# Past attention: who sums the fourth step of the softmax denominators, VectorE or TensorE

### What is the reference?

```python
rq = _split_heads(_lin(output, Wrq, brq))
rk = _split_heads(_lin(past_states, Wrk, brk))
rv = _split_heads(_lin(past_states, Wrv, brv))
rscores = jnp.einsum('bhsd,pbhtd->pbhst', rq, rk) * SCALE
rattn = jax.nn.softmax(rscores, axis=-1)
rctx = jnp.einsum('pbhst,pbhtd->pbhsd', rattn, rv)
recursive_output = _merge_heads(rctx).mean(axis=0)
```

### What was edited?

In odd groups (the second, fourth, sixth and eighth) VectorE adds the exponentials of the fourth step too, a third addition of 128x2048, and `sums` multiplies only the finished sum with ones: eight matmuls instead of sixteen. Even groups stay as they were. ScalarE's wait for a ring tile of an odd group's fourth step is for the addition instead of for the denominators.

```diff
     def adds_through(step):
-        return (STEPS - 2) * (step // STEPS) + min(max(1, step % STEPS), STEPS - 2)
+        group, c = divmod(step, STEPS)
+        return sum(adds_in(n) for n in range(group)) + min(max(1, c), adds_in(group))
+
+    def adds_in(group):
+        return STEPS - 1 if group % 2 else STEPS - 2
...
                 if s >= RING_EX:
-                    if (s - RING_EX) % STEPS == STEPS - 1:
-                        act.wait_ge(S["den"], (s - RING_EX) // STEPS + 1)
+                    group, c = divmod(s - RING_EX, STEPS)
+                    if c > adds_in(group):
+                        act.wait_ge(S["den"], group + 1)
                     else:
                         act.wait_ge(S["added"], adds_through(s - RING_EX))
...
                 if g:
                     take(g - 1)
-                for c in range(1, STEPS - 1):
+                for c in range(1, adds_in(g) + 1):
                     add(STEPS * g + c)
...
             def sums(g):
 
-                pe.wait_ge(S["added"], (STEPS - 2) * (g + 1))
-                last_step = ex[:, (STEPS * g + STEPS - 1) % RING_EX]
-                for n, part in enumerate((dens[g % 2], last_step)):
+                pe.wait_ge(S["added"], adds_through(STEPS * g + STEPS - 1))
+                parts = [dens[g % 2]]
+                parts += [ex[:, (STEPS * g + c) % RING_EX] for c in range(adds_in(g) + 1, STEPS)]
+                for n, part in enumerate(parts):
                     for k in range(2):
                         for j in range(HG):
                             last = pe.matmul(den_ps[HD * j:HD * (j + 1)], ones[:, 0:HD], part[:, j, k],
```

### What did one profiled run look like?

One profiled execution on the slowest core, in us unless ns is written; L12 is line 12 of the kernel. 1 busy time (PEld: TensorE's weight loads), 2 busy tenths in 40 slices (PEclk: granted clock), 3 DMA queues, 4 the chain that ended last, 5 costly groups with the idle time before them and its releaser, 6 DMA issues. The chain is left out here.

```text
span 1462.8 us, 39104 instructions
## 1 busy us (share of the span) xinstructions
PE 1310.2 (90%) x15512; PEld 693.5 (47%) x15512; DVE 1070.1 (73%) x510; ACT 1019.3 (70%) x1444; POOL 22.9 (2%) x20
## 2 busy tenths in 40 slices
PE   4999999999998899999999999499999986599996
PEld 3555555555554455555555554254464552344443
DVE  3999999999999899999999999523523674411101
ACT  2999999999999899999999999011202770132221
POOL 2000000000000000000000000001100000000000
PEclk8999999999999999999999999799999998699998
DMA  6444444444444444445444443040003001989960
GB/s 242 148 147 137 156 151 147 137 153 153 142 143 148 118 152 147 136 154 153 141 144 150 151 140 115 2 166 29 30 0 113 4 2 63 346 333 396 396 253 16
DMA packets 101234, 214.06 MB, mean 146 GB/s; under 512 B 9646, under 2 KB 10158, under 8 KB 101180
## 3 DMA queue, kind: packets, MB, share of 16 engines
q1 hardware_dynamic: 101180, 213.32, 43.8%
HBM read 212.76 MB, written 0.52 MB: 146 GB/s over the span
## 5 line engine op out<-in xcount | busy, mean ns | idle before, releaser
L452 DVE TENSOR_TENSOR rk<-rk,probs 128x4096 f32<-128x4096 f32 x196 | 867.4, 4426 | 22.1 <-ACT probs L339 15.1
L339 ACT ACTIVATE probs<-sc_three,bias 128x1536 f32<-128x1536 f32 x392 | 606.6, 1547 | 0.0
L524 PE MATMUL sc_one<-qt,kt 32*128 32x256 f32 x1572 | 446.9, 403 | 51.2 <-ACT probs L337 47.1
L524 PE MATMUL sc_three<-qt,kt 32*128 32x256 f32 x4716 | 452.4, 403 | 0.0
L554 PE MATMUL acc<-probs,nat 128*32 128x256 f32 x6272 | 421.5, 386 | 7.9 <-DVE raw L469 6.3
L524 PEld LDWEIGHTS sc_one<-qt,kt 32*128 32x128 f32 x1572 | 262.8, 185 | 236.7 <-ACT probs L337 215.2
L524 PEld LDWEIGHTS sc_three<-qt,kt 32*128 32x128 f32 x4716 | 278.5, 185 | 0.0
L337 ACT ACTIVATE probs<-sc_one,bias 128x512 f32<-128x512 f32 x392 | 271.8, 693 | 8.9 <-PE sc_three L524 8.7
L554 PEld LDWEIGHTS acc<-probs,nat 128*32 128x32 f32 x6272 | 164.2, 109 | 206.8 <-issue 130.7
L805 ACT ACTIVATE rk<-b_bank,brk_c 128x512 f32<-128x512 f32 x16 | 11.0, 685 | 111.7 <-PE b_bank L1047 111.7
L348 ACT ACTIVATE x_junk<-msk 128x256 f32<-128x256 int32 x198 | 84.3, 426 | 0.0
(11 more groups left out here) (249 smaller groups left out, 886.4 us busy)
## 6 DMA issues: line engine op xcount, KB each, us to landing
kt<-in_ctx_k SPq DMA_DIRECT2D x196, 256.0 KB, 2.7
nat<-in_ctx_v SPq DMA_DIRECT2D x196, 256.0 KB, 3.0
w<-in_w SPq DMA_DIRECT2D x16, 2048.0 KB, 17.9
msk<-in_mask_c SPq DMA_DIRECT2D x66, 384.0 KB, 3.0
rk<-in_w SPq DMA_DIRECT2D x8, 2048.0 KB, 15.9
wr<-in_w SPq DMA_DIRECT2D x4, 2048.0 KB, 12.5
past<-in_w SPq DMA_DIRECT2D x4, 2048.0 KB, 16.6
past<-in_past_t SPq DMA_DIRECT2D x1, 2048.0 KB, 17.3
```

The costliest lines, as they stand in the source:

```text
L339: act.activation(probs[:, u % SLOTS, 1:HG], three[:, u % 2], ACT.Exp, bias=bias[:, 1, at]).then_inc(S["exp"], 1)
L452: dve.tensor_tensor(into, into, probs[:, u % SLOTS:u % SLOTS + 2], ALU.add).then_inc(S["den"], 1)
L524: return pe.matmul(out, keys[rows], qt[rows, of], start=True, stop=True, tile_position=(HD * j, 0))
```

### How long did it take before?

| what | value |
| --- | --- |
| median of 3 runs | 1466.82 us (1465.28 to 1470.36) |
| the profiled execution | 1464.73 us, span 1462.8 us |
| first to last exponential of past attention, 1123.40 to 1209.00 us of the span | 85.60 us |
| PE busy in that stretch | 76.97 us |
| ACT busy in that stretch | 66.43 us |
| DVE busy in that stretch | 55.89 us |

### What did the forecast say?

TensorE's order was taken to bound past attention; net losses of 0.6 + 0.6 + 0.95 + 1.5 = 3.65 us in the second, fourth, sixth and last groups gave 1470.5 us, range 1467.5 to 1473.0 us (8 times in 10).

### What happened to the run time?

New time over old: 1.0043, so close to no change.

The changed kernel took 1472.09 us (median of 9 runs, 1470.35 to 1475.93); the kernel before took 1465.28 us in 9 runs (1463.99 to 1470.36). The ratio is 1.0043, with a 95% interval of 1.0029 to 1.0057: slower by 6.3 us (4.2 to 8.4), where 3.65 us had been forecast.

A forecast was written before the change was run, and what follows sets the result against it.

The forecast's parts named there:

- TensorE's order sets the pace and each delay shifts all behind it: Past attention: ScalarE's next exponentials wait for scores queued behind the previous group's sums; nothing gives back the 3.65 us lost.
- the saved products are worth 0.86 us a group: Sums of four odd groups: half the products go, offering 4 x 0.86 = 3.4 us, against a third addition of about 2.4 us.
- The sixth group's loss of 0.95 us: Sixth group, second state: one more division instruction and 0.65 us of slack, so about 0.95 us lost.
- The last group's loss of 1.5 us: Last group: TensorE already waits 1.65 us, so the third addition is paid in full, 2.4 - 0.87, about 1.5 us.
- The strongest way to the other side: Odd groups: addition hides in VectorE's idle time, sums do not wait, 3.4 us come off, to 1463.4 us; no separate chance given.

### Why was the prediction right, and which term it lacked?

The main cause of the slowdown: TensorE, whose program order sets the pace, has to wait for VectorE's third addition before it can form the sums of each odd group (the second, fourth, sixth and eighth), and the longest of these waits, 4.05 us at the end of past attention, is followed by a lower granted clock. The late sums cost 3.4 us and the clock 3.3 us in the traces, 6.8 us together; the times say 6.3 us (4.2 to 8.4).

- *That TensorE's order sets the pace and each delay shifts all behind it* was right. In the changed kernel the next scores come 0.64, 0.63 and 0.67 us later in the second, fourth and sixth group, with TensorE idle for 1.3 us each time and released by VectorE. Nothing inside past attention gave it back.
- *That the saved products are worth 0.86 us a group and the addition, begun late behind the division, costs more* was right: the addition moves the start of the sums by 1.5 us in the second group. The trace bears out 2.29 us for one addition. The Trainium skill ("VectorE: DVE Perf Modes", "The TRN2 errata", the fp32 `tensor_tensor` formula) gives 2291 ns for 2048 elements; the trace agrees with 2292.
- *The sixth group's loss of 0.95 us* was mis-sized: it was 0.67. Its slack had been read from the seventh group (0.65 us); its own was 0.95 us.
- *The last group's loss of 1.5 us* was right for the late start (1.52 us), and here the sum lacked a term, the clock. The prediction took the work behind the wait at its old speed. In the trace TensorE's idle time grew from 1.65 to 4.05 us, and behind it the granted clock averaged 0.62 over 9 us: four products of the gate behind past attention took 5.87 us instead of 3.70. With the wait filled by 32 products that nobody reads, so that 0.59 us stayed idle, the clock stayed at 1.00 and the whole kernel took 1.0023 (1.0010 to 1.0036) of the time before instead of the change's 1.0043 (1.0029 to 1.0057); the stretch of past attention and the gate was then 3.44 us longer than before, by the side of the forecast 3.65. With the third addition in the last group alone the clock was 0.50 and the kernel took 1.0035 (1.0019 to 1.0050); with that wait filled, the clock was 1.00, the stretch 4.7 us shorter and the time 0.9984 (0.9964 to 1.0005). The traces of these two pairs show that the idle time, not the addition as such, brings the clock down here. The times agree in direction, but the first pair's intervals just overlap, and the last kernel's time also has a faster end that the wait does not explain.
- *The strongest way to the other side, an addition hidden in VectorE's idle time,* did not happen: VectorE's idle time lies ahead of the division that opens a group's work (2.96 us ahead of the one behind the second group's sums, in the kernel before), while the third addition ends that work, right where TensorE asks for it.

So the direction and the late sums were foreseen, and the measured 1472.09 us lies within the stated 1467.5 to 1473.0; but 3.65 us of added time were named, and 6.3 us came, because the price of the lower clock was not in the sum. A slowdown of over 0.3%, which is what came, had been given a chance of 0.32, and a time within 0.3% one of 0.64. That the time lies in the range is partly luck: the forecast stood on a median before of 1466.82 us from three runs, and nine runs gave 1465.28; 6.3 us on top of 1466.82 would be 1473.1, just outside.

The Trainium skill ("TensorE: Matmul & The Clock Gate", "Part 1: The HAM clock gate") says that TensorE's clock goes between 1.2 and 2.4 GHz by how busy the engine has lately been. The traces of the last sums agree: 1.00 behind waits of 0.59 and 1.65 us, 0.50 to 0.62 behind 4.05 us.

What stays open: with the third addition in the second, fourth and sixth group alone past attention was 1.91 us longer, but the total was 0.9991 (0.9979 to 1.0004). A plain delay of 2.55 us, made by further products of TensorE, did the same (0.9995, 0.9983 to 1.0007). In both traces, and in that of the last group's addition with the wait filled, the last expert job ran at a higher clock: 16 of its records took 7.1 us instead of 9.1 to 9.5. This is more than one odd trace of each. The granted clock averaged over a whole run has a median of 0.9705, 0.970 and 0.972 in the runs of these three kernels (12, 12 and 6), and of 0.967 and 0.966 in the runs of the kernel before beside them. What raises it is not shown.

### What carries over to other kernels?

An engine with idle time can still be the one that is late: read from the timeline when its last result is ready and when the consumer asks for it, and pay only the difference. Where a change lengthens a wait of TensorE, look also at the work behind that wait, since a lower clock can cost more than the later start itself: here 3.3 us against 1.5 in the last group. Filling that gap with 32 discarded products (3.64 us) left the clock at 1.00 and took those 3.3 us out of the stretch; it did not make the change faster than the kernel before. Take the slack from the very group that the change touches, and read small differences from stretches of the trace, since the times of one kernel here spread by 5 us and more.

### What did the runs show of the hardware?

The same wait does not always end in the same clock. In the last expert job TensorE waits 3.03 or 3.04 us in all seven traces; behind it the same 16 records took 9.06 to 9.47 us in four of them (the kernel before, the change, the change with the wait filled, the third addition in the last group alone) and 7.10 to 7.11 us in the three others. That is 2.0 to 2.4 us between traces of different kernels; two traces of one kernel were not taken. The Trainium skill ("TensorE: Matmul & The Clock Gate", "Part 1: The HAM clock gate") says that the clock's control runs freely and does not start anew with the kernel, so that the point of a change varies; what is seen here would fit, and no run here isolates it.

Nor does it take one long wait. At the opening of past attention TensorE waits only 0.79 to 0.86 us ahead of each step's scores, and in the kernel before the granted clock was 0.74 on average from 1126.13 to 1132.71 us: the 16 records of the fourth step's scores took 1.86 us behind a wait of 0.86, where those of the third step took 1.15 behind the same wait. All seven traces have such a stretch.
